# Ten matmul look-ups, layers between the next tile's triples, and a new split of start-up work in a one-core recommender kernel

## The diff under test

Ten pairs of tile and field are looked up by matmul (four in tile 2, three each in tiles 3 and 4, from four tables); the look-up is done in two parts. In the loop, parts of the next tile's low triples stand between the layers. ScalarE clears `diag`, spreads fields 0 to 13 into it for every tile, spreads two groups rather than one of the other fields of tile 1, and copies the high groups of `fold`. All high triples of tile 1 come before the high transposes. VectorE's clearing of buffers and one hand-over (`cross_as_lower`) stand earlier. The batch is permuted on the host, and the triples' copy writes runs of 16 samples. In the diff, "..." marks lines left out.

```diff
 GAPS = 320
-LOOKED_UP = [4, 6, 10, 11, 15, 17, 22]
+TABLE_FIELDS = [4, 6, 10, 11]
+LOOKED_UP = [(1, 4), (1, 6), (1, 10), (1, 11), (2, 4), (2, 6), (2, 10), (3, 4), (3, 6), (3, 10)]
 STEPS = 8
...
-        BY_DVE = 3
+        BY_DVE = 2
...
             sp.dma_start(late_idx, late_ids.broadcast_to([TABLE_PARTS, looked * P])).then_inc(late_ids_in, 16)
-            for i, f in enumerate(LOOKED_UP):
+            for i, f in enumerate(TABLE_FIELDS):
                 sp.dma_start(table_sb[:, i, 0:STEPS * EMB],
...
                     for f in range(first, stop):
-                        if t == TILES - 1 and f in LOOKED_UP:
+                        if (t, f) in LOOKED_UP:
                             continue
...
         def _(dve):
+            nc.vector.memset(zero[:], 0.0).then_inc(zero_made, 1)
             nc.vector.memset(w1q[:], 0.0).then_inc(cleared, 1)
             nc.vector.memset(w1s[:, W1_AT[HIGH]:W1_AT[HIGH] + N_HIGH], 0.0)
+            nc.vector.memset(emb_t[:, :, ONE:THIRD], 1.0)
...
+            nc.vector.memset(stacked[:], 0.0).then_inc(zeroed, 1)
             dve.wait_ge(w1_in, 16)
...
             last.then_inc(w1c_made, 1)
-            nc.vector.memset(diag[:], 0.0).then_inc(cleared, 1)
-            dve.wait_ge(cleared, 2)
-            for g in range(GROUPS):
-                nc.vector.memset(diag[EMB * g:EMB * (g + 1), :, g, ONE:THIRD], 1.0)
...
-            nc.vector.memset(stacked[:], 0.0).then_inc(zeroed, 1)
             free_gap = iter(range(GAPS))
             def let_pool_read():
...
             def place_fields(n, part, and_diag=True):
                 first, stop = PARTS[part]
-                by_matmul = sum(first <= f < stop for f in LOOKED_UP) if n == TILES - 1 else 0
+                by_matmul = sum(t == n and first <= f < stop for t, f in LOOKED_UP)
                 dve.wait_ge(emb_in[n][part], 16 * (stop - first - by_matmul))
                 if by_matmul:
-                    dve.wait_ge(looked_up, 1)
+                    dve.wait_ge(looked_up, sum(t <= n for t, _ in LOOKED_UP))
                 nc.vector.transpose(emb_t[:, :, first:stop].rearrange("p s f -> p f s"),
...
                     dve.wait_ge(pairs_ready, 2 * n)
-                if n == 1:
-                    dve.wait_ge(diag_shared, 1)
+                    dve.wait_ge(diag_shared, n)
                 place_fields(n, 0, and_diag=False)
...
                 multiply_pairs(range(0, SPLIT)).then_inc(pairs_ready, 1)
+            def multiply_high(n):
                 if n:
                     dve.wait_ge(tri_ready, RUNS * 2 * n)
-                if n:
-                    spread_diag(nc.vector.tensor_copy, range(GROUPS), 0, SPLIT)
-            def multiply_high(n):
-                if n:
                     place_fields(n, 1)
...
                                                ALU.is_lt, ALU.mult).then_inc(one_hot_made, 1)
-            def look_up():
-                dve.wait_ge(found_made, FOUND_BANKS)
+            def look_up(units):
+                dve.wait_ge(found_made, units[-1] // 2 + 1)
                 dve.wait_ge(step_made, 1)
-                nc.vector.tensor_tensor(step_mask[:], step_of[:].unsqueeze(2).broadcast_to([P, looked, STEPS]),
-                                        step_no[:].unsqueeze(1).broadcast_to([P, looked, STEPS]),
-                                        ALU.is_equal).then_inc(step_made, 1)
-                dve.wait_ge(step_made, 2)
-                for i in range(looked):
+                for i in units:
+                    t, f = LOOKED_UP[i]
+                    at = t * FIELDS + f
+                    nc.vector.tensor_tensor(step_mask[:, i, :], step_of[:, at:at + 1].broadcast_to([P, STEPS]), step_no[:],
+                                            ALU.is_equal).then_inc(mask_made, 1)
+                for i in units:
+                    dve.wait_ge(mask_made, i + 1)
                     let_pool_read()
...
                                             ALU.mult).then_inc(masked_made, 1)
-                for i, f in enumerate(LOOKED_UP):
+                for i in units:
+                    t, f = LOOKED_UP[i]
                     dve.wait_ge(masked_made, i + 1)
-                    last = nc.vector.tensor_reduce(emb[:, TILES - 1, f * EMB:(f + 1) * EMB],
-                                                   found[:, i, :].rearrange("p (h k) -> p k h", k=EMB),
-                                                   mybir.AxisListType.X, ALU.add)
-                last.then_inc(looked_up, 1)
+                    nc.vector.tensor_reduce(emb[:, t, f * EMB:(f + 1) * EMB],
+                                            found[:, i, :].rearrange("p (h k) -> p k h", k=EMB),
+                                            mybir.AxisListType.X, ALU.add).then_inc(looked_up, 1)
+            def units_of(tiles):
+                return [i for i, (t, _) in enumerate(LOOKED_UP) if t in tiles]
             def find_steps():
                 dve.wait_ge(ids_in, 16)
-                for i, f in enumerate(LOOKED_UP):
-                    at = (TILES - 1) * FIELDS + f
-                    last = nc.vector.tensor_scalar(step_of[:, i:i + 1], idx[:, at:at + 1], STEPS - 1, None, ALU.bitwise_and)
-                last.then_inc(step_made, 1)
+                nc.vector.tensor_scalar(step_of[:], idx[:], STEPS - 1, None, ALU.bitwise_and).then_inc(step_made, 1)
+            dve.wait_ge(diag_zero, 1)
+            for g in range(GROUPS):
+                last = nc.vector.memset(diag[EMB * g:EMB * (g + 1), :, g, ONE:THIRD], 1.0)
+            last.then_inc(cleared, 1)
...
             last.then_inc(added, 1)
+            cross_as_lower(range(1, SPLIT)).then_inc(added, 1)
             place_fields(0, 1)
             multiply_middle()
-            cross_as_lower(range(1, SPLIT)).then_inc(added, 1)
             multiply_high(0)
...
             last.then_inc(added, 1)
-            for g, (a, b) in enumerate(HIGH_GROUPS):
-                dve.wait_ge(high_ps, g + 1)
-                nc.vector.tensor_copy(fold[0:ROWS[HIGH], HIGH, a:b, :].rearrange("p l h -> p (l h)"),
-                                      tower_ps[g][0:ROWS[HIGH], 0:(b - a) * H]).then_inc(high_used, 1)
+            look_up(units_of([1]))
             for n in range(1, TILES):
...
                 if n == 1:
-                    look_up()
+                    look_up(units_of([2, 3]))
             dve.wait_ge(h1_ready, TILES)
...
             pe.wait_ge(one_hot_made, 1)
-            pe.wait_ge(tables_in, 16 * looked)
-            for i in range(looked):
-                nc.tensor.matmul(tri_ps[:, i // 2, (i % 2) * WIDE:(i % 2 + 1) * WIDE], one_hot[:, i * P:(i + 1) * P],
-                                 table_sb[:, i, :], start=True, stop=True).then_inc(found_ps, 1)
+            pe.wait_ge(tables_in, 16 * in_tables)
+            for i, (_, f) in enumerate(LOOKED_UP):
+                nc.tensor.matmul(found_bank(i // 2)[:, (i % 2) * WIDE:(i % 2 + 1) * WIDE], one_hot[:, i * P:(i + 1) * P],
+                                 table_sb[:, TABLE_FIELDS.index(f), :], start=True, stop=True).then_inc(found_ps, 1)
             pe.wait_ge(early_used, len(EARLY_GROUPS))
...
                     pe.wait_ge(added, LOW_ADDED)
+                    pe.wait_ge(found_made, FOUND_BANKS)
                 if g >= len(tower_ps):
...
                     pe.wait_ge(diag_ready, n + 1)
-                    if type(n) is int:
-                        pe.wait_ge(found_made, FOUND_BANKS)
-                        pe.wait_ge(diag_shared, 1)
+                    pe.wait_ge(diag_shared, n + 1)
                 width = GROUPS * THIRD
...
             def make_z(n):
+                pe.wait_ge(high_used, 1)
                 for t in (LOW, HIGH):
+                    if t == HIGH:
+                        pe.wait_ge(high_used, len(HIGH_GROUPS))
                     pe.wait_ge(tri_used, n * (2 * RUNS) + RUNS * (t + 1))
...
             make_triples(0, LOW)
-            make_triples(0, HIGH, range(0, RUNS // 2))
+            make_triples(0, HIGH)
             pe.wait_ge(added, HIGH_ADDED)
...
                 transpose_group(tower_ps[g], HIGH, a, b).then_inc(high_ps, 1)
-            make_triples(0, HIGH, range(RUNS // 2, RUNS))
-            pe.wait_ge(high_used, len(HIGH_GROUPS))
             pe.wait_ge(vecs_in, 16)
...
             with pe.Fori(0, TILES - 1) as n:
                 make_z(n)
                 layer1(n)
+                make_triples(n + 1, LOW, range(0, 2))
                 layer2(n)
+                make_triples(n + 1, LOW, range(2, 4))
                 layer3(n)
-                make_triples(n + 1, LOW)
+                make_triples(n + 1, LOW, range(4, RUNS))
                 make_triples(n + 1, HIGH)
             make_z(TILES - 1)
             layer1(TILES - 1)
...
             act.dma_start(wt1d_sb[:], wt1[2 * H:2 * H + DENSE, :]).then_inc(dense_w_in, 16)
+            act.wait_ge(zero_made, 1)
+            nc.scalar.copy(diag[:].rearrange("p s g l -> p (s g l)"),
```

(52 more changed lines are left out.)

## The program it belongs to

```python
e = jnp.stack([tbl_0[ids[:, 0]], ..., tbl_25[ids[:, 25]]], axis=1)          # [512, 26, 32]
x1 = einsum('bik,bjk,hij->bhk', e, e, W1) + b1                              # 128 outputs
x2 = einsum('bik,bjk,hij->bhk', x1, e, W2) + b2
z = sum over k of concatenate([x1, x2], axis=1)                             # [512, 256]
h = concatenate([z, dense_ctx], axis=1)                                     # 16 dense columns
h = maximum(h @ W_top1 + b_top1, 0)                                         # 512
h = maximum(h @ W_top2 + b_top2, 0)                                         # 256
y = h @ W_top3
```

## Where the time went without the edit

| what | us |
|---|---|
| median of three runs | 172.01 (171.39 to 172.06) |
| the profiled execution: its own time / span in the trace | 171.33 / 169.5 |
| PE busy | 152.6 (90% of the span) |
| VectorE busy | 104.4 (62%) |
| ScalarE busy | 96.5 (57%) |
| GpSimd busy | 97.7 (58%) |
| chain that ended last: PE / issue / DVE / POOL | 65% / 12% / 8% / 7% |

### Its profile

One profiled execution on the slowest core, in us unless ns is written; L12 is line 12 of the kernel. 1 busy time (PEld: TensorE's weight loads), 2 busy tenths in 40 slices (PEclk: granted clock), 3 DMA queues, 4 the chain that ended last, 5 costly groups with the idle time before them and its releaser, 6 DMA issues.

```text
span 169.5 us, 3786 instructions
## 1 busy us (share of the span) xinstructions
PE 152.6 (90%) x1304; PEld 147.2 (87%) x1304; DVE 104.4 (62%) x614; ACT 96.5 (57%) x228; POOL 97.7 (58%) x106
## 2 busy tenths in 40 slices
PE   6799999354998999979999998999999889999984
PEld 6799999244998999959999997899999879999983
DVE  1688829999998994799908836931989920000010
ACT  3079988832897750147997013699901259991021
POOL 6777777777777777777777777777772000000000
PEclk9999999955899999999999999999999999999999
DMA  5975930010100100011011000000100000000000
GB/s 128 387 130 132 260 110 16 12 16 13 18 12 14 19 12 12 12 16 16 12 15 16 12 12 15 12 12 16 15 14 8 0 0 0 0 0 0 4 0 0
DMA packets 6160, 6.33 MB, mean 37 GB/s; under 512 B 2281, under 2 KB 5220, under 8 KB 6146
## 3 DMA queue, kind: packets, MB, share of 16 engines
q1 hardware_dynamic: 2946, 4.50, 8.0%
q0 software_dynamic: 3136, 1.60, 7.4%
q10 hardware_dynamic: 64, 0.07, 0.1%
HBM read 6.16 MB, written 0.00 MB: 36 GB/s over the span
## 4 chain that ended last, share of the span: by engine, by line
PE 65%; issue 12%; DVE 8%; POOL 7%; DMA 5%; ACT 2%
PE tri_ps L680 24%; PE z_ps L692 23%; POOL emb L306 7%; PE h_ps L721 6%; PE h_ps L737 4%; DVE fold_t L447 3%; DMA emb<-in_tbl,idx 3%; PE h_ps L702 2%; PE y_ps L747 1%; DVE emb_t L402 1%; DMA idx<-in_ids 1%; ACT h_sb L855 1%; DVE pairs L372 1%; DVE diag L265 1%; PE h_ps L697 1%
## 5 line engine op out<-in xcount | busy, mean ns | idle before, releaser
L306 POOL DMA_INDIRECT emb<-in_tbl,idx x97 | 96.0, 990 | 29.9 <-issue 29.3
L824 ACT COPY triples<-tri_ps 112x352 f32<-112x352 f32 (+1 forms) x64 | 49.7, 854 | 4.6 <-PE tri_ps L680 4.4
L680 PEld LDWEIGHTS tri_ps<-diag,pairs 128*112 128x112 f32 (+1 forms) x512 | 49.8, 176 | 0.7 <-issue 0.7
L680 PE MATMUL tri_ps<-diag,pairs 128*112 128x108 f32 (+1 forms) x512 | 50.4, 261 | 0.0
L692 PE MATMUL z_ps<-triples,fold 106*128 106x128 f32 (+1 forms) x352 | 40.0, 275 | 0.0
L692 PEld LDWEIGHTS z_ps<-triples,fold 106*128 106x128 f32 (+1 forms) x352 | 39.6, 192 | 0.0
L372 DVE TENSOR_TENSOR pairs<-emb_t 128x384 f32<-128x384 f32 (+13 forms) x108 | 35.6, 399 | 0.2
L402 DVE STREAM_TRANSPOSE emb_t<-emb 128x448 f32<-128x448 f32 (+3 forms) x16 | 9.4, 588 | 23.4 <-DMA emb<-in_tbl,idx 16.9
L579 DVE TENSOR_SCALAR h_sb<-tri_ps,vec_sb 128x128 f32<-128x128 f32 x2 | 0.6, 346 | 27.6 <-PE tri_ps L721 27.6
L265 DVE COPY diag<-emb_t 32x256 f32<-32x256 f32 (+3 forms) x57 | 16.4, 287 | 1.0
L840 ACT ACTIVATE z_sb<-z_ps,b2x 128x128 f32<-128x128 f32 x4 | 1.5, 367 | 26.2 <-PE z_ps L692 26.2
(11 more groups left out here) (97 smaller groups left out, 151.0 us busy)
## 6 DMA issues: line engine op xcount, KB each, us to landing
emb<-in_tbl,idx POOLq DMA_INDIRECT x97, 2.4
wt_sb<-in_W_top SPq DMA_DIRECT2D x2, 512.0 KB, 8.5
triples<-in_tbl SPq DMA_DIRECT2D x7, 125.0 KB
w_sb<-in_L_rec_W SPq DMA_DIRECT2D x1, 768.0 KB, 5.8
w_sb<-in_L_rec_W SPq DMA_DIRECT2D x1, 576.0 KB, 7.0
triples<-in_late_ids SPq DMA_DIRECT2D x1, 437.5 KB
w_sb<-in_L_rec_W SPq DMA_DIRECT2D x1, 338.0 KB, 4.3
w_sb<-in_L_rec_W SPq DMA_DIRECT2D x1, 320.0 KB, 7.1
```

What stands on the lines that cost most here:

```text
L306: nc.gpsimd.indirect_dma_start(out=emb[:, t, col:col + EMB], out_offset=None, in_=tables[f], in_offset=bass.IndirectOffsetOnAxis(ap=idx[:, ...
L680: last = nc.tensor.matmul(tri_ps[0:ROWS[t], run % BANKS, q * width:(q + 1) * width], pairs[:, s, START[t]:START[t + 1]], diag[:, s, :, :]. ...
L824: nc.scalar.copy(dst[:, r * PER_BANK:(r + 1) * PER_BANK, :, :], tri_ps[0:ROWS[t], run % BANKS, 0:PER_BANK * GROUPS * THIRD].rearrange("p ( ...
```

## On the chip

The kernel now needs 3.7% less time.

The changed kernel takes 165.52 us in the median (164.08 to 166.45 over four runs), beside 171.93 us for the kernel before (171.39 to 172.06, also over four). The ratio is 0.9625, 95% interval 0.9547 to 0.9704: 6.4 us less. The profiled execution took 165.03 us with a span of 163.2 us, against 169.5 us before.

A forecast was written before the change was run, and what follows sets the result against it. The prediction took TensorE to set the end from the first z on. From 172.0 us it subtracted 3.5 us for the loop and 1.5 us for the start, giving 167.0 us, range 164.7 to 170.0.

The forecast's parts named there:

- The loop's term: In the loop, the next tile's triples fill TensorE's waits for ScalarE between layers; three passes, about 3.5 us.
- The start's term: Before tile 1's z, all triples come first and the high transposes last, sparing TensorE's stop for VectorE's hand-overs; 1.5 us.
- the hold: At the start, ScalarE, with 16 copies and one fold copy still before z, could hold z until 57 to 58.
- The gathers: Three fewer gathers end about 3.9 us earlier, at 123.7; tile 4's fields ready near 127.4, asked for near 129.2.
- The way to slower that was named: Triples copy reading PSUM across 27-element strides goes from 0.8 to 1.3 us; end near 180 us; slower overall 0.06.

## Review

### Why the prediction was right in the sum, and where its terms were off

The forecast was 167.0 us, from 3.5 us in the loop and 1.5 us at the start; 165.5 us was measured. In the two traces of the changed kernel the start brought 3.35 us and the loop 2.96, or the start 0.94 us and the loop 4.53. No trace has the forecast's pair. That both sums, 6.3 and 5.5 us, come within 1.3 us of its 5.0 us is in part luck: where the start brought more, the loop brought less.

**The main cause.** The new order of the loop, made possible by rows of tiles 2 to 4 that are ready earlier. It fills TensorE's waits for ScalarE between the layers with matmuls of the next tile, and the time from one tile's z to the next falls from 30.5 to 29.0 us. With that order alone taken back the kernel took 170.67 us, so all the rest of the change is worth 1.4 us by itself (3.9 us in the one execution, of 168.16 us, that kept the higher mean clock). With that order alone put into the old kernel it took 175.94 us, 3.9 us more than the old kernel. Neither part explains the 6.4 us; the two together do. The number of gathers alone does not decide: with seven look-ups spread over tiles 2 to 4 the kernel has the 97 gathers of the old one and took 167.65 us. There tile 3's last gather starts at 97.2 us; in the old kernel with the new order it started at 104.4 us, behind five more gathers, and TensorE waited 4.40 us for tile 3.

**The loop's term: right mechanism, wrong size.** The forecast took the 1.17 us of idle time a pass, 3.5 us in all. Where the gathers do not interfere the pass shrank by 1.5 us, 4.5 us over three. TensorE's busy time in a pass fell too, from 29.32 to 29.00 us in the two traces; why it did was not tried. In the profiled execution, where TensorE started earliest, 1.07 us of waits for the diagonal came in, the passes lost 1.6 us by them, and only 2.96 us were left.

**The start's term: a fair number for the wrong reason.** By the forecast's terms TensorE would reach z near 56.4 (42 plus 12.8 plus 1.6), but ScalarE, with copies of 0.8 us each, could hold it until 57 to 58. The 1.5 us follows from neither: against z at 58.14 the first gives 1.7 us and the hold 0.1 to 1.1 us. ScalarE's copies took 0.49 us, and 60 of the 64 waited for TensorE. Putting the slow form of the copy back, 0.87 us each, left the time at 165.87 us (its trace ran these triples at half clock; at full clock none was taken). What holds z until 57.2 is TensorE's clock: a trace shows it, and by their mean clock it was so in five of the eight executions timed of the changed kernel. In the kernel before, TensorE ran the low transposes at half clock (0.50 up to 43.5 us) and tile 1's triples at 0.96 and more. Now these transposes end earlier, TensorE waits about 1 us for the diagonal, and the half clock, when it lasts, falls on tile 1's triples: 14.78 us in place of 12.49. Why it lasts in some executions stays open. Executions at a mean clock of 0.988 to 0.99 took 164.1 to 165.1 us, those at 0.969 took 165.8 to 166.5 us. The forecast said nothing of the clock. It also missed that VectorE's first fields come 1.1 us earlier (24.1 to 24.2 against 25.3 us in the old kernel); four tables are loaded in place of seven, but no run separates that.

**The gathers: the mechanism was seen, the edge was not.** The forecast gave tile 4 a margin of 1.8 us (ready at 127.4, asked for at 129.2), though its own terms, 123.7 and 3 us, make it ready at 126.7. In the profiled execution TensorE waited 0.39 us there and 0.68 us at tile 3; in the one at the lower clock it waited for nothing, with tile 4 ready at 127.97 and asked for at 129.46. The last gather started at 124.9 and 124.5, not at 123.7, and from there it took 3.5 us until tile 4 was ready. With seven look-ups, three more gathers, the time was 167.65 us, so the last three look-ups bring 1.8 us. And the kernel before was already within 0.24 us of waiting for tile 3, which a look at when VectorE's last diagonal copy ended (106.58) would have shown.

**The way to slower that was named did not come.** It was a slower copy of the triples out of PSUM, 21 us for the 16 of a tile where TensorE needs 12.5, with an end near 180 us. (Those terms, four times, give 34 us, not the 13 us from 167 to 180.) The copy now reads PSUM in steps of 27 elements and writes 16 samples in a row, and it became faster, 0.49 in place of 0.85 us. The Trainium skill, page SBUF — State Buffer, in the section on the DMA port swizzle, says that SBUF has lines of 16 bytes and that each access that moves on to another line pays. The trace is in line with that for the writes: single fp32 samples lay 512 bytes apart before, and now four lie in each such line. Read and write order changed together, so no run prices them apart, and that the writes made the copy faster is not shown. The way to slower that was real is another one: matmuls placed ahead of data that is not there.

### What to carry to other kernels

Work of the next tile fills an engine's waits only if its inputs are there by then; if they are not, an in-order engine also holds up the older work placed behind it, and the same new order that gains about 4.5 us in the changed kernel cost 3.9 us in the old one. So before moving work forward, compare when its last input is ready with the new time of asking, tile by tile, and not for the last tile alone. When two chains are nearly equal, shortening one brings only their difference: here an earlier start by 2.4 us ended 0.9 us earlier.

### What the runs showed of the hardware

- The same program ran tile 1's triples in 12.49 or 14.78 us, by whether TensorE's granted clock was 1.00 or 0.50 to 0.52 (2.4 or 1.2 GHz) from 41 to 46 us, after a stretch (34 to 41 us) in which it was busy 4.0 of 7 us in both, at a mean clock of 0.76 and 0.62.
- A wait of 4.40 us cost more than itself: the clock went to 0.50, and two groups of 16 instructions behind it took 6.2 us (3.32 plus 2.85) where they take 3.7 us (1.73 plus 1.97).
- ScalarE's copy of 352 elements from PSUM took 0.45 us writing 16 in a row with reads 27 elements apart, and 0.78 us reading in order and writing single ones 512 bytes apart.
